# Four attentions: values and row sums in one product, causal masks by products of 64 rows

### What does this kernel compute?

```python
scores = jnp.einsum('bhtd,bhsd->bhts', q, k) * scale
causal = jnp.triu(jnp.ones((T, T), dtype=bool), k=1)
scores = jnp.where(causal[None, None], -jnp.inf, scores)
attn = jax.nn.softmax(scores, axis=-1)
attn = jnp.nan_to_num(attn, nan=0.0)
out = jnp.einsum('bhts,bhsd->bhtd', attn, v)
out = out.transpose(0, 2, 1, 3).reshape(B, T, N_HEADS * HEAD_DIM)
return out @ Wo.T
```

### Which lines change?

The weights of the values product hold, for each head, eight columns of v and eight of ones, so that one product gives outputs and sums, and the separate sums are gone. The rows then come out as v, sums, v, sums of two heads, in two halves of columns. They are copied out as before, written to memory, and read back sorted: outputs in `o_in_rows[:, 0]`, sums in `o_in_rows[:, 1]`. The output weights are reordered to match. VectorE's reciprocal stands one pair later in the step, and waits for the reads. In the causal stages (not the band and differential ones) each mask is added by two pairs of products of 64 rows; the two products of a pair use different rows of the array and different slots' halves, and the second pair covers 64 columns of each 128.

```diff
+            def sort(e):
+                sp.wait_ge(sem("evacuated"), e + 1)
+                if e >= 1:
+                    sp.wait_ge(sem("o_read"), 64 * e)
+                    sp.wait_ge(sem("normed"), e + 1)
+                sp.dma_start(o_rows[:, :, :, :].rearrange("i k d c -> (i k d) c"),
+                             o_sb[:, :, :].rearrange("p b c -> p (b c)")).then_inc(sem("o_written"), 16)
+                sp.wait_ge(sem("o_written"), 16 * (e + 1))
+                for k in (1, 0):
+                    for b in range(2):
+                        sp.dma_start(o_in_rows[64 * b:64 * b + 64, k, :], o_rows[:, k, :, SEQ * b:SEQ * b + SEQ]
+                                     ).then_inc(sem("o_read"), 16)
+            for s in range(NBATCH + 4):
+                if s >= 4:
+                    sort(s - 4)
+                if s < NBATCH:
+                    stack(s, s % NSTACK)
...
             def masks(x, mask):
                 for u in range(2):
-                    out = x[:, u, 0:SEQ] if band else x[:, u, :].rearrange("p (a n) -> p a n", n=P)[:, 0:3:2, :]
-                    pe.matmul(out, ident_b[:, :], mask[:, :], start=True, stop=False)
+                    pe.matmul(x[:, u, 0:SEQ], ident_b[:, :], mask[:, :], start=True, stop=False)
+            def half_masks(x, mask, order):
+                for n, half in enumerate(order):
+                    cols = slice(0, P) if n == 0 else slice(64 * half, 64 * half + 64)
+                    for u in range(2):
+                        r = slice(SLOT * u, SLOT * u + SLOT)
+                        pe.matmul(x[:, u, :].rearrange("p (a n) -> p a n", n=P)[:, 0:3:2, cols], halves[r, half, :],
+                                  mask[r, half, :, cols], start=(n == 0), stop=False)
...
-                        mm = pe.matmul(o_ps[rows, 0, cols], v[:, t, i, own], pr, start=(j == 0 and t == 0),
-                                       stop=(j == 3 and t == VT - 1))
+                        mm = pe.matmul(o_ps[rows, j // 2, cols], v[:, t, i, own], pr, start=(j % 2 == 0 and t == 0),
+                                       stop=(j % 2 == 1 and t == VT - 1))
                 mm.then_inc(sem("o_done"), 1)
-            def sums(j):
-                own = ones[:, :, :].rearrange("p g c -> p (g c)")[:, 32 * j:32 * j + 32]
-                for t in range(1 if band else 2):
-                    for i in range(4):
-                        rows = slice(32 * i, 32 * i + 32)
-                        mm = pe.matmul(o_ps[rows, 1, P * t:SEQ], own, prob[j % 2][:, i, SEQ * t:SEQ * t + SEQ - P * t],
-                                       start=(j == 0 and t == 0), stop=(j == 3 and (band or t == 1)))
-                mm.then_inc(sem("summed"), 1)
...
-                        if k >= 2 and k % 2 == 1:
-                            sums(k // 2 - 1)
...
                 if b is not None:
                     values(b, bp, 3)
-                    sums(3)
...
                     if later(e, 1):
-                        act.wait_ge(sem("normed"), after(e - 1, 1, 2))
+                        act.wait_ge(sem("o_written"), after(e - 1, 16, 16))
                     act.activation(o_sb[:, :, :], o_ps[:, :, 0:SEQ], ACT.Copy).then_inc(sem("evacuated"), 1)
...
-                dve.wait_ge(sem("evacuated"), after(e, 1, 1))
-                dve.reciprocal(rec[:, :], o_sb[:, 1, :]).then_inc(sem("inverted"), 1)
+                dve.wait_ge(sem("o_read"), after(e, 64, 64))
+                dve.reciprocal(rec[:, :], o_in_rows[:, 1, :]).then_inc(sem("inverted"), 1)
...
-                    if e is not None and k == 1:
+                    if e is not None and k == 2:
                         divide(e)
-                    if e is not None and k == 2:
+                    if e is not None and k == 3:
                         normalise(e)
-                    if e is not None and k == 3 and nan_guard:
+                    if e is not None and k == 4 and nan_guard:
                         guard(e)
```

More of the change, by code:

```diff
@@ L267, in _, with attention_stage @@
                 dve.wait_ge(dve_shifted, NBATCH // 4)
-def attention_stage(nc, name, src, w, consts, scratch, finish, band=False, nan_guard=False):
+def attention_stage(nc, name, src, w, consts, scratch, o_rows, finish, band=False, nan_guard=False):
     with ExitStack() as ctx:
@@ L294, in attention_stage @@
         ident_b = st.sb("ident_b", [P, P], BF16)
-        mask_s = st.sb("mask_s", [P, 2 * P], BF16)
-        mask_t = st.sb("mask_t", [P, 2 * P], BF16)
+        mask_s = st.sb("mask_s", [P, 2 * P] if band else [P, 2, 2, P], BF16)
+        mask_t = st.sb("mask_t", [P, 2 * P] if band else [P, 2, 2, P], BF16)
+        halves = st.sb("halves", [P, 2, P], BF16) if not band else None
         pick = st.sb("pick", [P, NH, P], BF16)
-        ones = st.sb("ones", [P, 4, 40])
         hb = [st.sb(f"hb{i}", [P, KLEN]) for i in range(NSTACK)]
@@ L306, in attention_stage @@
         kst = [st.sb(f"kst{i}", [P, NPAIR, KLEN], BF16) for i in range(NSTACK)]
-        v_pad = [st.sb(f"v_pad{i}", [P, VT, 4, 4, 40]) for i in range(2)]
+        v_pad = [st.sb(f"v_pad{i}", [P, VT, 4, 2, 4, 2 * HD]) for i in range(2)]
         neg = st.sb("neg", [P, NH, TILES])
@@ L328, in attention_stage @@
         loads = [(wq[:, :], w["wq"]), (wk[:, :], w["wk"]), (wv[:, :], w["wv"]), (wo[:, :], w["wo"]),
-                 (ident_b[:, :], w["ident_b"]), (pick[:, :, :], w["pick"]), (mask_s[:, :], w["mask_s"]),
-                 (mask_t[:, :], w["mask_t"]), (ones[:, :, :], w["ones"])]
+                 (ident_b[:, :], w["ident_b"]), (pick[:, :, :], w["pick"]), (mask_s[:], w["mask_s"]),
+                 (mask_t[:], w["mask_t"])]
         if band:
@@ L333, in attention_stage @@
         else:
-            loads += [(wqs[:, :], w["wqs"]), (wks[:, :], w["wks"]), (cos[:, :], w["cos"]), (sin[:, :], w["sin"])]
+            loads += [(halves[:, :, :], w["halves"]), (wqs[:, :], w["wqs"]), (wks[:, :], w["wks"]), (cos[:, :], w["cos"]), (sin[:, :], w["sin"])]
         NLOAD = 16 * len(loads)
-        NSET = 3 + (2 * NSTACK if band else 0)
+        NSET = 5 + (2 * NSTACK if band else 0)
         NROPE = 2 if band else 4
@@ L385, in stack @@
                             sp.dma_start(to, of).then_inc(sem("stacked"), 16)
-            for b in range(NBATCH):
-                stack(b, b % NSTACK)
+            def sort(e):
[15 more added lines that the diff above has]
+                    stack(s, s % NSTACK)
             sp.wait_ge(sem("stacked"), NBATCH * NREAD)
+            sp.wait_ge(sem("o_read"), 64 * NBATCH)
         @block.gpsimd
@@ L396, in _ @@
             for i in range(2):
-                pool.memset(v_pad[i][:, :, :, :, :], 0.0).then_inc(sem("consts_set"), 1)
+                pool.memset(v_pad[i][:, :, :, :, :, :], 0.0).then_inc(sem("consts_set"), 1)
             pool.memset(m_parts[:, :, :, :], 0.0).then_inc(sem("consts_set"), 1)
+            pool.wait_ge(sem("consts_set"), NSET - 2)
+            for i in range(2):
+                ones = v_pad[i][:, :, :, :, 0:4:3, HD:2 * HD].rearrange("p t i b k d -> p (t i b) k d")
+                pool.memset(ones, 1.0).then_inc(sem("consts_set"), 1)
             pool.wait_ge(sem("consts_set"), NSET)
@@ L577, in step @@
                         wait_for_slot(s, 1 + 2 * k)
-                        masks(slot[(1 + 2 * k) % 3], mask_s)
+                        if band:
+                            masks(slot[(1 + 2 * k) % 3], mask_s)
+                        else:
+                            half_masks(slot[(1 + 2 * k) % 3], mask_s, (0, 1))
                     if b is not None:
                         wait_for_slot(s, 2 + 2 * k)
-                        masks(slot[(2 + 2 * k) % 3], mask_t)
+                        if band:
+                            masks(slot[(2 + 2 * k) % 3], mask_t)
+                        else:
+                            half_masks(slot[(2 + 2 * k) % 3], mask_t, (1, 0))
                     if f is not None:
@@ L621, in step @@
                         if k % 2 == 0 and (k >= 4 or later(b, 1)):
-                            act.wait_ge(sem("summed"), after(b, 4, k // 2 - 1))
+                            act.wait_ge(sem("o_done"), after(b, 4, k // 2 - 1))
                         x = slot[(2 + 2 * k) % 3]
@@ L787, in diff_attention_stage @@
         v_in = [st.sb(f"v_in{i}", [P, 2, 8, HD]) for i in range(NSTACK)]
-        v_pad = [st.sb(f"v_pad{i}", [P, 2, 2, 2, 4, 40]) for i in range(2)]
+        v_pad = [st.sb(f"v_pad{i}", [P, 2, 2, 4, 4, 2 * HD]) for i in range(2)]
         q_raw = [st.sb(f"q_raw{i}", [P, 32, P], BF16) for i in range(2)]
@@ L811, in diff_attention_stage @@
                  (slot_sides[:, :], w["slot_sides"]), (ident_b[:, :], w["ident_b"]), (mask_s[:, :], w["mask_s"]),
-                 (mask_t[:, :], w["mask_t"]), (pick[:, :, :], w["pick"]), (ones[:, :, :], w["ones"]),
+                 (mask_t[:, :], w["mask_t"]), (pick[:, :, :], w["pick"]),
                  (lam_in[:, :, :], w["lam"])]
         NLOAD = 16 * len(loads)
-        NSET = 7
```

(71 more changed lines are left out.)

44 lines of the change are left out of this document (20 added, 24 removed).

### Where does the old version spend its time?

The page is one execution under the profiler, slowest core; times in us unless marked ns, Lnnn a source line. Parts: engine busy times, 40 slices in busy tenths (PEclk is TensorE's granted clock), DMA queues, the critical chain, the costliest instruction groups (busy, mean ns, idle before and its releaser), DMA issues. The chain is left out here.

```text
span 4132.0 us, 83353 instructions
## 1 busy us (share of the span) xinstructions
PE 3267.9 (79%) x32545; PEld 1839.5 (45%) x32545; DVE 2096.6 (51%) x4489; ACT 1534.7 (37%) x3081; POOL 843.7 (20%) x883
## 2 busy tenths in 40 slices
PE   4999557865999699948999997997488886599744
PEld 2555344532555344425555553442255552355433
DVE  2666372322444422225555552225699997365452
ACT  2434202212333222223433443335688783244410
POOL 1111006812110144422212111330100000211003
PEclk7999678976899699968999997999599998799857
DMA  2211006311121233312222211222200002222023
GB/s 76 69 51 45 7 24 179 45 31 53 53 59 37 68 97 95 97 42 44 48 41 41 49 18 46 71 69 77 71 12 7 12 7 83 64 60 58 23 56 106
DMA packets 256356, 226.00 MB, mean 55 GB/s; under 512 B 100762, under 2 KB 207012, under 8 KB 251716
## 3 DMA queue, kind: packets, MB, share of 16 engines
q1 hardware_dynamic: 242884, 210.67, 19.3%
q0 software_dynamic: 13120, 10.27, 1.8%
HBM read 161.03 MB, written 59.81 MB: 53 GB/s over the span
## 5 line engine op out<-in xcount | busy, mean ns | idle before, releaser
L624 ACT ACTIVATE att_prob<-att_slot 128x768 f32<-128x768 f32 (+1 forms) x384 | 283.9, 740 | 456.2 <-PE att_slot L517 311.4
L730 DVE TENSOR_REDUCE att_neg<-att_slot 128x6 f32<-128x768 f32 (+1 forms) x384 | 329.8, 862 | 241.6 <-PE att_slot L492 147.4
L1202 DVE TENSOR_REDUCE att_neg<-att_slot 128x6 f32<-128x768 f32 x256 | 244.4, 956 | 228.4 <-PE att_slot L998 224.8
L1123 ACT ACTIVATE att_prob<-att_slot 128x768 f32<-128x768 f32 x256 | 207.6, 811 | 331.1 <-PE att_slot L1012 331.0
L2838 PE MATMUL e_g_ps<-main_hT,e_in_gate_w 128*128 (+1 forms) x528 | 269.8, 596 | 3.4 <-PEq L1819 2.2
L2850 PE MATMUL e_out_ps<-e_hid,e_in_down_w 128*128 128x512 f32 x528 | 266.4, 595 | 1.7 <-POOL e_hid L2884 1.7
L2884 POOL TENSOR_TENSOR e_hid<-e_mid,e_weight 128x512 f32<-128x512 f32 x128 | 162.2, 1267 | 228.2 <-PE e_out_ps L2850 136.5
L2897 DVE TENSOR_TENSOR e_mid<-e_act,e_u_ps 128x512 f32<-128x512 f32 x128 | 88.2, 689 | 227.9 <-PE e_u_ps L2841 218.2
L1718 DVE TENSOR_TENSOR ssm_moved<-ssm_kept,ssm_feed_ps 128x256 f32<-128x256 f32 x512 | 188.0, 405 | 8.5 <-PE ssm_feed_ps L1593 8.2
L1712 DVE SCALAR_TENSOR_TENSOR ssm_kept<-ssm_decay_ps,ssm_states 128x256 f32<-128x256 f32 x512 | 189.7, 408 | 1.0 <-DVE ssm_states L1723 0.5
L475 PE MATMUL att_slot<-att_mask_t,att_ident_b 128*128 128x256 bf16 x768 | 151.3, 279 | 44.5 <-DVE att_neg L730 38.6
(11 more groups left out here) (513 smaller groups left out, 6644.5 us busy)
## 6 DMA issues: line engine op xcount, KB each, us to landing
e_weight<-spread_rows SPq DMA_DIRECT2D x256, 128.0 KB, 3.0
stack_rows<-att_parts SPq DMA_DIRECT2D x192, 96.0 KB, 2.3
e_weight<-spread_rows SPq DMA_DIRECT2D x64, 256.0 KB, 3.2
att_qst<-stack_rows SPq DMA_DIRECT2D x96, 96.0 KB
att_kst<-stack_rows SPq DMA_DIRECT2D x96, 96.0 KB
att_qst<-stack_rows SPq DMA_DIRECT2D x96, 64.0 KB
att_kst<-stack_rows SPq DMA_DIRECT2D x96, 64.0 KB
diff_q<-att_parts SPq DMA_DIRECT2D x64, 96.0 KB, 1.9
```

The costliest lines, as they stand in the source:

```text
L624: act.activation(prob[(k // 2) % 2][:, 2 * (k % 2):2 * (k % 2) + 2, :], x[:, :, 0:SW], ACT.Exp, scale=SCALE).then_inc(sem("exped"), 1)
L730: dve.tensor_reduce(neg[:, 2 * k:2 * k + 2, :], x, AX.X, ALU.max, negate=True).then_inc(sem("maxed"), 1)
L1123: act.activation(prob[(k // 2) % 2][:, 2 * (k % 2):2 * (k % 2) + 2, :], slot_of("t", k)[:, :, 0:SW], ACT.Exp, scale=SCALE).then_inc(sem("e ...
L1202: dve.tensor_reduce(neg[:, :, k, :], x, AX.X, ALU.max, negate=True).then_inc(sem("maxed"), 1)
```

### How long did it take before?

| | |
|---|---|
| median of 3 runs | 4131.96 us (4131.77 to 4139.48) |
| profiled execution | 4134.11 us, span 4132.0 us |
| TensorE products, share of the span | 3267.9 us, 79% |
| VectorE | 2096.6 us, 51% |
| ScalarE | 1534.7 us, 37% |
| window 80 to 400 us, causal attention 0 | TensorE 286.97 us, VectorE 199.85, ScalarE 124.87, granted clock 0.96 |
| window 985 to 1345 us, band attention 1 | TensorE 334.78 us, VectorE 163.75, ScalarE 114.58, granted clock 0.87 |
| window 1835 to 2490 us, differential attention 2 | TensorE 588.23 us, VectorE 361.21, ScalarE 254.18, granted clock 0.95 |
| window 3570 to 3905 us, causal attention 3 | TensorE 301.59 us, VectorE 196.41, ScalarE 137.31, granted clock 0.99 |

### What was predicted before the run?

TensorE, busy some nine tenths of each attention stage, was taken to set the pace together with VectorE's maxima. Gains of 64, 25 and 16 (105 us) less 48 + 24 (72) for the round trip gave 33 off: 4099 us, range 4045 to 4160.

### Did it help?

Slower: a run takes 5.8% more time than it did.

The changed kernel takes 4375.94 us (4371.09 to 4378.67), the kernel before 4131.86 in the same comparison: ratio 1.0583, 95% interval 1.0567 to 1.0600. It is 244 us slower; the forecast was 33 us faster.

The account below looks back on a forecast made before the run.

Parts of the forecast that it names:

- 1 us of blocking in three of four steps: At VectorE's reciprocal in the four attentions, waiting for the round trip through memory: 12 x 4 = 48 us lost.
- the rows' arrival: In the new round trip: sorted rows land some 6 to 8 us after the copy out begins, just when VectorE reaches its reciprocal.
- 2.3 us: In the new round trip through memory: a write and a read land at about 2.3 us each.
- The rival: Round trip 3 us after VectorE's turn, behind the stack's transfers in the same queue: 168 against 105 us, 4195 us; slower 0.24.
- The gain by removed work: Causal stages: 1.4 us a step for sums, some 0.6 for masks; 32 us a stage, 64 for both.
- the ring of mask, scores and maximum: In the attention iteration without values or sums: TensorE waits for VectorE's maximum before the next mask, 1.72 us round.
- the drain: At each of the four attention stages' ends: the round trip costs 6 us more, 24 in all.
- The band: Band attention stage, with shorter maxima: the change may give 25 us.
- The sign: Differential stage: five odd iterations a step gain from the lost sums, about 16 us off; VectorE's reciprocal paces the others.

### Why was the prediction wrong?

**The main cause.** The change sends the attention's output and row sums through memory between the copy out of PSUM and the reciprocal on VectorE. VectorE works through its instructions in order: when the sorted rows are late it takes no row maxima, frees no slot, and TensorE stops. Moving the reciprocal, multiplication and guard three or four pairs of heads later in the causal and band stages, with every transfer and product left as it was, brought the changed kernel from 4375.94 to 4137.28 us. So the place where VectorE waits for the trip is worth 239 us, 235.4 of them in these three stages, about the whole loss of 244; that is shown. That the time then equals that of the kernel before (ratio 1.0012, 0.9995 to 1.0030) is chance: the three stages turned from 185.5 us lost into 49.9 gained, and the differential stage still lost 43.6.

**The step that failed: 1 us of blocking in three of four steps.** The prediction put the rows' arrival 6 to 8 us after the copy out begins, "just when VectorE reaches its reciprocal", and so the blocking at 12 x 4 x 1 = 48 us. In a step of attention 0 followed through the trace, VectorE was there 6.6 us after the copy began, as forecast, but the rows came after 14.1, and it stood 7.5. Over the causal and band stages it stood 231.6 us in 44 pieces, and 39.3 in the differential stage. Three things were missed in the trip:

- The queue was busy. When the copy ended it was still to issue the next stack's twelve reads, and the write left 4.6 us late. Issuing the write and the sorted reads ahead of those twelve cut the time from the copy's end to the reciprocal from 13.5 to 6.8 us in a step, and the whole to 4220.64 us.
- Behind those reads, 4.35 us passed between the issue of the write and that of the first sorted read; with the queue's order turned it was 2.04. The prediction took 2.3 us, read from another write of the kernel before.
- The four sorted reads took 2.5 us to issue and another 2.0 to land. The Trainium skill, "SBUF — State Buffer", section "The DMA setup-cost knee", says that a transfer pays about 2 us whatever its size, mostly until it is confirmed. The trace agrees for the landing, 2.0 us after the last issue; the queue's own 2.5 us come on top.

**The rival was the right mechanism at too low a price.** The prediction's case for slower was a trip that comes 3 us late behind the stack's transfers, 4195 us. Those transfers were half of the trip, but the lateness was 231.6 / 44 = 5.3 us on average (7.5 in that step), and a second cost was in no term of the sum: the clock.

**The missing term: TensorE's clock.** After the stop of 8.88 us TensorE resumed at a granted clock of 0.50 and stayed there some 4 us; over attention 0 the clock fell from 0.92 to 0.80, over the band from 0.84 to 0.73. The Trainium skill, "TensorE: Matmul & The Clock Gate", section "HAM oscillation — how this bites in real kernels", describes a kernel that waits for a transfer in each tile and starts each one at half clock. This trace agrees, with 1.00 before the stop and 0.50 after it. The later reciprocal gave back 235.4 us in the three stages, 57 more than the 178.5 us by which the wait shrank; the slow stretches may be that difference, but no run set them apart.

**The gain by removed work: right in kind, too small for a step of the causal stages.** The prediction expected 2.0 us a step there, 1.4 for the sums and 0.6 for the masks. With the trip hidden in the causal and band stages (sorted rows issued first, reciprocal two pairs later) the kernel took 4112.30 us (ratio 0.9950, 0.9931 to 0.9968), and a steady step of attention 0 fell from 20.0 to 17.05 us, so by 3.0. The masks alone, put on the kernel before, gave 0.8 of that, 24.5 us in the two causal stages and 30 in the whole (4104.18 us, ratio 0.9936); the sums then gave about 2.2, if the two add. The prediction held the ring of mask, scores and maximum at 1.72 us; it fell to 1.56. As whole stages, with the drain inside, the two causal ones came out 30.6 and 30.3 us shorter, where 32 less 6 for the drain were forecast. The band, put at 25 us, gained 28.6 with the reciprocal four pairs later and 12.6 with it two pairs later and the rows issued first; why the second is less is open. The drain, a stage's last steps, in which no new sequence enters, was mis-sized too: 6 us a stage were forecast, and in attention 0 of the changed kernel its last two reciprocals alone waited 8.80 and 7.94 us, where the last of the kernel before waited 1.61.

**The sign was wrong in the differential stage.** The prediction took 16 us off it for the lost sums; it grew by 54.2 us and kept most of that (49.9) in the kernel that hides the trip in the other stages. In the kernel before the sums kept TensorE busy at the end of a step while VectorE cuts the maxima, and the clock stayed at 1.00. Without them it falls to 0.50 at the start of the next step, and the projection there takes 2.93 us for 1.56. Products that nobody reads, put into that hole alone, held the clock there but changed little (748.6 of 756.1 us): it now fell behind the next hole, where VectorE waits for the sorted rows and takes its first reciprocal. With the reciprocals placed two maxima later as well, the stage fell to 690.2 us, 11.7 below the kernel before. So with those products in place the later reciprocals were worth 58 us, more than the whole loss of the stage. Whether they act by the wait, by the clock or by the first one's place directly behind another long VectorE instruction stays open; so does whether the added products were needed at all, since the later reciprocals were not run without them.

### What carries over to other kernels?

Before data is sent through memory in a pipelined loop, read when the queue that must carry it comes free, not just how long one transfer lands, and place the consumer on an in-order engine that much later. Here issuing the trip first gave 155 us, the later consumer 239, and both together 264. Later has a limit: with the consumer four pairs later, attention 0 waited at each step's end for what hangs on it, 43.0 us in 16 waits, and its steady steps stayed at 20.1 us, against 17.05 with two pairs and the rows issued first.

Work taken from TensorE counts only where something else doesn't hold the ring, and where TensorE then idles the next products may run at half clock: look at the granted clock of the stretch that follows each new hole. A change of two parts is to be timed in parts: here the masks alone gave 30 us that the round trip hid.

### What was not expected of the hardware?

- Issuing a sorted read takes longer than issuing the write: 578 ns for one read of 64 KB into 64 partitions, in rows of 1 KB, but 356 ns for the write of 256 KB from 128 partitions (medians of 192 and 48).
- The clock fell without a stop like that of 8.88 us: at the end of a differential step of the changed kernel TensorE idled 0.91 and 1.33 us around 0.86 us of products, and from about two us later its products ran slower, at a granted clock of 0.66 and then 0.50. In the kernel before, with 0.42 us of idling at that place, it stayed at 1.00.
